# First attention phase of a five-layer kernel: all units written out, value products in halves, and all turned tiles through the three rotating banks

## The chip, the cores and the metric

One core of one Trainium2 chip runs the whole program in one launch. The metric is the device time of one execution in microseconds (us). The engines are PE (TensorE, matrix products), DVE (VectorE), ACT (ScalarE), POOL (GpSimd) and SP (SyncE, here only a DMA queue).

## The reference, cut to what matters

Four layers run one after the other. The change touches only the first, an attention over x of shape (4, 1024, 128) with a rotary embedding, 16 heads of 8 numbers, and a full softmax over 1024 keys (no mask):

```python
x = layernorm(x)
q, k, v = split(x @ w_qkv.T)              # 16 heads of 8
q, k = rope(q), rope(k)
out = softmax(q @ k.T * 8 ** -0.5) @ v    # 4 batches x 16 heads, 1024 x 1024 each
out = out @ w_out.T + b_out
```

Behind it come a local attention with its feed-forward (two layers in a loop), a middle phase, eight experts, and a second attention with the output. They are the same in both kernels.

## The kernel before, in words

Each phase is a block in which every engine has its own instruction stream. Semaphores order the streams, and a barrier closes the phase. Three pieces matter here.

**The entering phase** (`enter_phase`, ends at about 142 us) works on 8 chunks of 512 tokens: layer norm on DVE, with the square root on ACT (`root`, line 1038), turning and five products on PE, rotation on DVE and POOL, then the split of the fp32 result into three bf16 parts (`first_part` 1056 and `second_part` 1060 on ACT, `remainder` 1099 and `third_part` 1105 on DVE), and the stores of the parts to DRAM. Each chunk's stores are 16 DMA issues, 8 from SP (`store_first`) and 8 from ACT (`store_second`, line 948 for both). `chunk_turns` runs the stages as a software pipeline: in the turn t an engine does, in the order of its list, the stage (k, what) for chunk t + k. ACT's list is values_copy (1), stream_copy (2), store_second (0), first_part (1), root (3), second_part (1). `first_part` waits until the stores of the chunk two before it have landed, since it overwrites their tile.

**The first attention** (`split_attention`, 143 to 896 us) has 16 units, each one batch and four heads. A unit has 64 steps: two halves of 512 queries, times 8 chunks of 128 keys, times 4 heads. In a step PE forms shifted scores (keys by queries, 128x512, line 316) into one of three rotating banks (`stbank`, 4 to 6), and ACT takes the exponential of it into `probs` (line 387). Four steps are a group. After a group's fourth step PE forms the value products of the group before (line 326): four fp32 products, one per head, each 32 columns of the array wide, 512 query columns each, accumulated in bank 7. So that the exponentials don't overflow, the queries carry three extra rows with the negated maximum of each query. The maxima of the coming half are computed while the current one runs: 32 jobs a unit, one every two steps, each two products (line 290) into a slot of two banks (`wide`, banks 0 to 3, two slots in turn), and a DVE maximum over 1024 scores (line 417), which frees the slot. When the 16 jobs of a half are done, POOL negates and splits the maxima (lines 225 to 235), PE turns them (line 299) into a slot of `wide`, DVE copies them (line 423), and SP writes them with six DMAs into rows of Q (line 256), for which PE waits at steps 0 and 32. The finished sums of a half are copied by ACT (line 380), turned by PE in four pieces (line 306) into a slot of `wide`, and normalised from there by DVE (lines 428 and 430). So DVE works through one list of 36 jobs a unit in order, and PE may fill a slot only when the job two before has released it.

Units 0 and 15 are written out on every engine, and unit 1 on ACT. The others are loops of two units an iteration, in which the thresholds of waits and the DMA addresses are computed in registers.

Of the kernel before, what the change touches and what calls it, by code (L numbers as in the profile page):

```python
# [9 lines left out]
ALU = mybir.AluOpType  # L10
# [81 lines left out]
def split_attention(nc, sem, arena, bank, identb, identf, qk_rows, v_rows, out_rows):  # L92
# [11 lines left out]
    RING = 2 * heads  # L104
# [3 lines left out]
    FIRST = AHEAD + 1  # L108
    JOBS = WIDE + 4
    extra = {heads + 3: ("out", 1), LAG + heads: ("turn", 1), HALF + heads + 3: ("out", 0), LAG + HALF + heads: ("turn", 0)}  # L110

    def plan(first, last):

        jobs = []
        for step in range(STEPS):
            if step % 2 == 0:
                if step < LAG:
                    jobs.append((step, "max", AHEAD + step // 2))
                elif not last:
                    jobs.append((step, "next", (step - LAG) // 2))  # L120
            elif step in extra or step - 1 in extra:
                which = extra[step] if step in extra else extra[step - 1]
                if not (first and which == ("out", 1)) and not (last and which == ("turn", 0)):
                    jobs.append((step, *which))
        return [(step, n + first, kind, which) for n, (step, kind, which) in enumerate(jobs)]

    def id_of(kind, which, last=False):
        return next(n for _, n, k, w in plan(False, last) if (k, w) == (kind, which))
# [17 lines left out]
    accs = arena.f32(N)  # L146
    rden = arena.f32(2, CT * heads)
# [13 lines left out]
    s_acc = sem(name + "_acc")  # L161
    s_chain = sem(name + "_chain")
    NL = 4 * len(RUNS) + 1
    ROWS = 2 * MR

    def wide(n):

        return bank.run(2 * (n % 2), 2)

    def stbank(n):  # L170

        return bank[4 + n % 3]

    acc = bank[7]
    CHAIN = 2

    def st_free(eng, base, n, before):

        if n >= 3:
            eng.wait_ge(s_exp, base + (n - 2))  # L180
        elif before:
            eng.wait_ge(s_exp, base + (1 - before + max(j for j in range(before) if j % 3 == n % 3)))

    def slot_free(eng, base, n):

        if not isinstance(base, int) or base + n >= 2:
            eng.wait_ge(s_jobdone, base + (n - 1))

    def job_base(u):

        return u * JOBS + (FIRST - 1)

# [4 lines left out]
    with nc.Block() as block:  # L197
# [17 lines left out]
        def _(pool):  # L215
# [21 lines left out]
            negate(0, 0, HT)  # L237
            negate(1, 1, job_base(0) + next(n for _, n, k, w in plan(True, False) if (k, w) == ("max", WIDE - 1)) + 1)
            with pool.Fori(0, UNITS - 1) as v:
                negate(2 * v + 2, 0, job_base(v) + id_of("next", HT - 1) + 1)  # L240
                negate(2 * v + 3, 1, job_base(v + 1) + id_of("max", WIDE - 1) + 1)

        @block.sync
        def _(sp):
# [14 lines left out]
            def unit(u, s, following):  # L259

                if following:
                    sp.wait_ge(s_exp, u * STEPS)
                    load(sp, u + 1, 1 - s, 0)
                    load(sp, u + 1, 1 - s, 1)
                    sp.wait_ge(s_pv, u * GROUPS)
                    load_values(u + 1, 1 - s)
                rows(s, 1, job_base(u) + id_of("turn", 1, not following) + 1)
                if following:
                    rows(1 - s, 0, job_base(u) + id_of("turn", 0) + 1)
# [3 lines left out]
            rows(0, 0, HT + 2 + 1)  # L273
            sp.wait_ge(s_cleared_later, 1)
            unit(0, 0, True)
            with sp.Fori(0, UNITS // 2 - 1) as i:
                unit(2 * i + 1, 1, True)
                unit(2 * i + 2, 0, True)
            unit(UNITS - 1, 1, False)
# [3 lines left out]
        def _(pe):  # L283
            def max_scores(s, k, n, keys, wait):
# [3 lines left out]
                if keys == 0:  # L288
                    wait()
                ins = nc.tensor.matmul(wide(n)[:, CW * keys:CW * (keys + 1)],  # L290
# [5 lines left out]
            def max_transpose(u, half, n, wait):  # L296
                pe.wait_ge(s_parts, 2 * u + half + 1)
                wait()
                nc.tensor.transpose(wide(n)[:, 0:P // 2].bitcast(BF16), maxall, identb).then_inc(s_job, 1)

            def outputs(u, half, n, wait):

                pe.wait_ge(s_acc, 2 * u + half + 1)
                wait()
                for t in range(CT):
                    last = nc.tensor.transpose(wide(n)[:, P * t:P * (t + 1)],
                                               accs[:, CW * half + P * t:CW * half + P * (t + 1)], identf)
                last.then_inc(s_job, 1)

            def shifted_scores(u, s, step, first):  # L310
# [3 lines left out]
                st_free(pe, STEPS * u, step, 0 if first else STEPS)  # L314
                rows = slice(RT * r, RT * r + KP + MR)
                nc.tensor.matmul(stbank(step), K[s][rows, c // CT, hp, P * (c % CT):P * (c % CT + 1)], Q[s][rows, half, hp, :],  # L316
                                 start=True, stop=True).then_inc(s_st, 1)

            def values(u, s, g, first):

                half, c = divmod(g, TB)
                pe.wait_ge(s_exp, STEPS * u + heads * (g + 1))
                if c == 0 and not (first and half == 0):
                    pe.wait_ge(s_acc, 2 * u + half)
                for h in range(heads):
                    last = nc.tensor.matmul(acc[M * h:M * (h + 1), :], V[s][:, c, M * h:M * (h + 1)],  # L326
                                            probs[:, (heads * g + h) % RING, :],
                                            start=(c == 0), stop=(c == TB - 1), tile_position=(0, M * h))
                last.then_inc(s_pv, 1)

            def unit(u, s, first=False, last=False):
                base = job_base(u)
                jobs = plan(first, last)
                for step in range(STEPS):
                    if step % HALF == 0:
                        pe.wait_ge(s_rows[s][step // HALF], arrived(ROWS, u, s))
                    shifted_scores(u, s, step, first)
                    if step == LAG and not last:
                        pe.wait_ge(s_load[1 - s], arrived(NL, u + 1, 1 - s))
                    for at, n, kind, which in jobs:  # L340
                        def wait():
                            slot_free(pe, base, n)
                        if kind in ("max", "next") and at in (step, step - 1):
                            max_scores(s if kind == "max" else 1 - s, which, n, step - at, wait)
                        elif at == step and kind == "turn":
                            max_transpose(u + 1 - which, which, n, wait)
                        elif at == step and kind == "out":
                            outputs(u - which, which, n, wait)
                    if step % heads == heads - 1:
                        if step >= heads:  # L350
                            values(u, s, step // heads - 1, first)
                        elif not first:
                            values(u - 1, 1 - s, GROUPS - 1, False)

            pe.wait_ge(s_load[0], 16 * NL)
            n = 0
            for k in range(AHEAD):
                for keys in range(2):
                    max_scores(0, k, n, keys, lambda: slot_free(pe, 0, n))
                n += 1  # L360
                if k == HT + 1:
                    max_transpose(0, 0, n, lambda: slot_free(pe, 0, n))
                    n += 1
            unit(0, 0, first=True)
            with pe.Fori(0, UNITS // 2 - 1) as i:
# [3 lines left out]
            values(UNITS - 1, 1, GROUPS - 1, False)  # L369
            n = len(plan(False, True))  # L370
            outputs(UNITS - 1, 1, n, lambda: slot_free(pe, job_base(UNITS - 1), n))

        @block.scalar
        def _(act):
            def outputs(u, half, earlier):

                if earlier:
                    act.wait_ge(s_job, job_base(u - 1 + half) + id_of("out", half) + 1)
                act.wait_ge(s_pv, GROUPS * u + TB * (half + 1))
                nc.scalar.activation(accs[:, CW * half:CW * (half + 1)], acc, ACT.Copy).then_inc(s_acc, 1)  # L380

            def unit(u, second=False, first=False):
                for n in range(STEPS):
                    act.wait_ge(s_st, STEPS * u + n + 1)
                    if n >= RING or not first:
                        act.wait_ge(s_pv, GROUPS * u + n // heads - 1)
                    nc.scalar.activation(probs[:, n % RING, :], stbank(n), ACT.Exp, scale=scale)\  # L387
                        .then_inc(s_exp, 1)
                    if n == heads and not first:
                        outputs(u - 1, 1, not second)  # L390
# [2163 lines left out]
```

## Time and profile before

| | |
|---|---|
| runs | 2752.72 us median of 3 (2749.09 to 2753.55) |
| profiled execution | 2740.82 us, span 2739.1 us |
| PE, DVE, ACT, POOL busy | 82%, 60%, 52%, 27% |
| entering phase | ends at about 142 us |
| first attention | 143 to 896 us |

The span is from the first to the last instruction of the profiled execution. Busy time of PE comes from modelled ends of pipelined products. In the code a unit is one of 16, a half is half of a unit, and each half has one turned maximum copy (line 423). The time from one such copy to the next is the pace of the phase.

### The profile page before, as it was taken

Reading aid. Unit: us, or ns where it says so; the run is one execution under the profiler, and the core shown is the slowest. Engines: PE = TensorE matmul, PEld = TensorE weight load, DVE = VectorE, ACT = ScalarE, POOL = GpSimd, SP = SyncE. Lnnn points to the kernel's source line nnn. Section 1 sums busy time; section 2 is a strip of 40 time slices with the busy share of each in tenths; the row PEclk is TensorE's granted clock in tenths of the full one; section 3 lists DMA queues with packets and bytes.
Section 4 is the critical chain, followed back from the end, with each engine's and each line's share of the span. In section 5 each row is a group of like instructions: output and inputs, shape, how many; then the busy total and the mean of one; then the engine's idle time right before and its main releaser. Section 6 shows DMA issues by size and latency. Waiting matters only on the chain. (4 is left out here: it accounts for less than half of the span.)

```text
span 2739.1 us, 55070 instructions
## 1 busy us (share of the span) xinstructions
PE 2255.2 (82%) x17268; PEld 1001.4 (37%) x17268; DVE 1653.4 (60%) x2416; ACT 1429.9 (52%) x2876; POOL 728.5 (27%) x878
## 2 busy tenths in 40 slices
PE   4369888888888699977599996673379999999995
PEld 2112222222222376754367773441243222222224
DVE  5479888888885477745477754443025555555542
ACT  1227777777777367752276662251124444444442
POOL 2100000000000578742387861101300101010125
PEclk8669999999999799998899998896688999999998
DMA  4511010101010222222222212286240111111113
GB/s 130 160 47 31 30 39 20 39 20 39 20 39 1 67 53 51 53 49 73 75 50 52 54 43 68 76 224 177 91 113 24 47 33 36 46 46 41 28 34 84
DMA packets 202870, 164.72 MB, mean 60 GB/s; under 512 B 55610, under 2 KB 173300, under 8 KB 202484
## 3 DMA queue, kind: packets, MB, share of 16 engines
q1 hardware_dynamic: 193944, 153.34, 20.7%
q10 hardware_dynamic: 6748, 5.69, 0.8%
q0 software_dynamic: 2048, 4.20, 0.6%
q8 instruction: 53, 0.87, 0.1%
q14 instruction: 77, 0.63, 0.1%
HBM read 90.92 MB, written 54.53 MB: 53 GB/s over the span
## 5 line engine op out<-in xcount | busy, mean ns | idle before, releaser
L417 DVE TENSOR_REDUCE arena<-banks 128x1 f32<-128x1024 f32 x512 | 606.5, 1220 | 87.8 <-PE banks L290 75.2
L387 ACT ACTIVATE arena<-banks 128x512 f32<-128x512 f32 x1024 | 535.8, 603 | 198.2 <-PE banks L316 197.9
L778 DVE TENSOR_REDUCE arena<-banks 128x1 f32<-128x1024 f32 x256 | 312.9, 1224 | 284.3 <-PE banks L640 284.3
L755 ACT ACTIVATE arena<-banks 128x512 f32<-128x512 f32 x512 | 278.0, 595 | 355.2 <-PE banks L676 355.2
L290 PE MATMUL banks<-arena 48*128 48x512 bf16 x1024 | 341.4, 399 | 64.2 <-DMA arena<-qk 37.4
L316 PE MATMUL banks<-arena 51*128 51x512 bf16 x1024 | 318.0, 387 | 57.8 <-ACT arena L387 56.0
L640 PE MATMUL banks<-arena 32*128 32x512 f32 x1024 | 297.2, 670 | 14.1 <-DMA arena<-qk 12.2
L669 PE MATMUL banks<-arena 32*128 32x512 f32 x1024 | 300.6, 647 | 0.0
L686 PE MATMUL banks<-arena 128*64 128x512 f32 x1024 | 276.6, 619 | 0.0
L326 PE MATMUL banks<-arena 128*32 128x512 f32 x2048 | 276.3, 612 | 0.1
L316 PEld LDWEIGHTS banks<-arena 51*128 51x128 bf16 x1024 | 77.6, 94 | 376.4 <-ACT arena L387 344.4
L1265 POOL TENSOR_TENSOR arena<-arena 128x16 f32<-128x16 f32 x64 | 186.4, 2912 | 68.9 <-DVE arena L1469 67.9
L225 POOL TENSOR_TENSOR arena<-arena 128x16 f32<-128x16 f32 x32 | 7.0, 219 | 666.0 <-DVE arena L417 666.0
L1259 POOL TENSOR_TENSOR arena<-arena 128x1024 f32<-128x1024 f32 x64 | 151.3, 2363 | 56.7 <-issue 45.2
L669 PEld LDWEIGHTS banks<-arena 32*128 32x128 f32 x1024 | 85.3, 185 | 208.2 <-ACT arena L755 201.4
L593 POOL TENSOR_TENSOR arena<-arena 128x8 f32<-128x8 f32 x32 | 6.5, 203 | 539.2 <-DVE arena L778 539.2
L1295 PE MATMUL banks<-arena 128*128 128x512 f32 x256 | 129.5, 630 | 14.7 <-DVE arena L1489 9.8
L1434 ACT ACTIVATE arena<-banks,arena 128x128 f32<-128x128 f32 x512 | 139.7, 402 | 0.4 <-DVE arena L1495 0.4
L1269 POOL TENSOR_TENSOR arena<-arena 128x1024 f32<-128x1024 f32 x64 | 121.9, 1904 | 19.0 <-PE banks L1312 17.4
L290 PEld LDWEIGHTS banks<-arena 48*128 48x128 bf16 x1024 | 76.1, 94 | 138.9 <-DVE arena L417 93.4
L1448 ACT ACTIVATE arena<-banks 128x512 f32<-128x512 f32 x64 | 38.3, 598 | 143.6 <-PE banks L1367 143.6
L676 PE MATMUL banks<-arena 3*128 3x512 bf16 x512 | 107.0, 380 | 0.0
(218 smaller groups left out, 3431.9 us busy)
## 6 DMA issues: line engine op xcount, KB each, us to landing
arena<-arena SPq DMA_DIRECT2D x128, 132.0 KB, 2.3
v<-arena SPq DMA_DIRECT2D x64, 256.0 KB, 3.3
arena<-v SPq DMA_DIRECT2D x32, 512.0 KB
arena<-qk SPq DMA_DIRECT2D x62, 256.0 KB
qk<-arena SPq DMA_DIRECT2D x64, 128.0 KB, 2.4
stream<-arena SPq DMA_DIRECT2D x24, 256.0 KB, 2.3
arena<-qk SPq DMA_DIRECT2D x62, 96.0 KB
arena<-in_L_attn_x SPq DMA_DIRECT2D x16, 256.0 KB, 3.6
```

Of the source, the lines that this page charges most:

```text
L290: ins = nc.tensor.matmul(wide(n)[:, CW * keys:CW * (keys + 1)], Q[s][RT * r:RT * r + KP, half, hp, P * t:P * (t + 1)], K[s][RT * r:RT * r ...
L316: nc.tensor.matmul(stbank(step), K[s][rows, c // CT, hp, P * (c % CT):P * (c % CT + 1)], Q[s][rows, half, hp, :], start=True, stop=True).t ...
L326: last = nc.tensor.matmul(acc[M * h:M * (h + 1), :], V[s][:, c, M * h:M * (h + 1)], probs[:, (heads * g + h) % RING, :], start=(c == 0), s ...
L387: nc.scalar.activation(probs[:, n % RING, :], stbank(n), ACT.Exp, scale=scale)\
L417: nc.vector.tensor_reduce(rowmax[half][:, at:at + 1], wide(n), AX.X, ALU.max).then_inc(s_jobdone, 1)
L640: ins = nc.tensor.matmul(wide(n)[:, CW * keys:CW * (keys + 1)], Q[s][rows, at:at + P], K[s][rows, CW * keys:CW * (keys + 1)], start=True, ...
L669: nc.tensor.matmul(stbank(n), K[s][at:at + hd, P * c:P * (c + 1)], Q[s][at:at + hd, CW * half:CW * (half + 1)], start=True, stop=False, ti ...
L686: last = nc.tensor.matmul(acc[M * h:M * (h + 1), :], V[s][:, c, M * h:M * (h + 1)], probs[:, step_of(h, c) % RING, :], start=(c == 0), sto ...
L755: nc.scalar.activation(probs[:, n % RING, :], stbank(n), ACT.Exp, scale=scale).then_inc(s_exp, 1)
L778: nc.vector.tensor_reduce(rowmax[half][:, h, t:t + 1], wide(n), AX.X, ALU.max).then_inc(s_jobdone, 1)
L1259: nc.gpsimd.tensor_tensor(rot, t1, t2, ALU.add).then_inc(s["rot"], 1)
L1265: nc.gpsimd.tensor_tensor(rnorm, clipped, power, ALU.pow).then_inc(s["rn"], 1)
```

## The change

- In `split_attention` every engine's loop over units is a Python loop: all 16 units are written out, so that every threshold and address is a constant.
- The value products of a group are issued in two parts of 256 query columns, at two odd steps: part 0 three steps after the group's last step of scores has been issued, part 1 two steps later. `probs` holds 16 steps in place of 8.
- Turned maxima and turned outputs go through the rotating banks of the shifted scores. A list `entries` puts four of them between the 64 steps (68 entries a unit). ACT copies them out (maxima into `maxrows`, outputs into a new tile `turned`), and DVE normalises from `turned`. DVE's list has only the 32 maxima and the two normalisations, and `wide` holds nothing but maxima jobs.
- POOL waits for the turn of the half before, and ACT copies the finished sums one step later.
- In `enter_phase` ACT's list has `root` ahead of `first_part`, and `store_second` at its end.

```diff
-    RING = 2 * heads
+    RING = 4 * heads
...
-    extra = {heads + 3: ("out", 1), LAG + heads: ("turn", 1), HALF + heads + 3: ("out", 0), LAG + HALF + heads: ("turn", 0)}
...
+    beside = {2 * heads + 1: ("out", 1), LAG + heads + 1: ("turn", 1), HALF + 2 * heads + 1: ("out", 0),
+              HALF + LAG + heads + 1: ("turn", 0)}
+    TURNS = STEPS + len(beside)
+
+    def entries(first, last):
+
+        list_ = [("turn", 0)] if first else []
         for step in range(STEPS):
...
+            list_.append(("step", step))
+            if step in beside and not (first and beside[step] == ("out", 1)) and not (last and beside[step] == ("turn", 0)):
+                list_.append(beside[step])
+        return list_
...
+    def ring_free(eng, u, e, first):
+
+        if e >= 3:
+            eng.wait_ge(s_exp, TURNS * u + (e - 2))
...
     SP
-                sp.wait_ge(s_jobdone, done)
+                sp.wait_ge(s_exp, done)
...
     PE
-            def max_transpose(u, half, n, wait):
+            def max_transpose(u, half, e):
                 pe.wait_ge(s_parts, 2 * u + half + 1)
-                wait()
-                nc.tensor.transpose(wide(n)[:, 0:P // 2].bitcast(BF16), maxall, identb).then_inc(s_job, 1)
...
+                nc.tensor.transpose(stbank(e)[:, 0:P // 2].bitcast(BF16), maxall, identb).then_inc(s_st, 1)
...
+            def values(u, s, g, part, first, last):
 
                 half, c = divmod(g, TB)
...
+                cols = slice(CW // 2 * part, CW // 2 * (part + 1))
                 for h in range(heads):
...
+                    ins = nc.tensor.matmul(acc[M * h:M * (h + 1), cols], V[s][:, c, M * h:M * (h + 1)],
+                                           probs[:, (heads * g + h) % RING, cols],
...
+                    shifted_scores(s, which, e)
...
+                    k = AHEAD + which // 2
+                    if k < WIDE:
+                        max_scores(u, s, k, which % 2)
+                    elif not last:
+                        max_scores(u + 1, 1 - s, k - WIDE, which % 2)
+                    g, at = divmod(which - 7, heads)
+                    if at % 2 == 0:
+                        part = at // 2
+                        if g >= 0:
+                            values(u, s, g, part, first, last)
...
-            with pe.Fori(0, UNITS // 2 - 1) as i:
+            for i in range(UNITS // 2 - 1):
...
     ACT
+                elif kind == "turn":
...
+                    nc.scalar.activation(maxrows[which], stbank(e)[:, 0:P // 2].bitcast(BF16), ACT.Copy).then_inc(s_exp, 1)
+                else:
...
+                    nc.scalar.activation(turned[:, CW * which:CW * (which + 1)], stbank(e), ACT.Copy).then_inc(s_exp, 1)
...
-                    if n == heads and not first:
-                        outputs(u - 1, 1, not second)
...
+                    if (kind, which) == ("step", heads + 1) and not first:
+                        collect(u - 1, 1)
...
     DVE
+            def outputs(u, half, done):
+                dve.wait_ge(s_exp, done)
+                out = turned[:, CW * half:CW * (half + 1)].rearrange("p (t h m) -> p t h m", t=CT, h=heads)
...
     enter_phase
-            chunk_turns(act, ((1, values_copy), (2, stream_copy), (0, store_second), (1, first_part), (3, root), (1, second_part)))
+            chunk_turns(act, ((1, values_copy), (2, stream_copy), (3, root), (1, first_part), (1, second_part), (0, store_second)))
```

## Rows read from the trace of the kernel before

**Rows 1.** The page, busy tenths in 40 slices of 68.5 us

```profile
PE   4369888888888699977599996673379999999995
...
PEclk8669999999999799998899998896688999999998
```

**Rows 2.** A stretch of 100 us: PE, PEld, DVE, ACT, POOL busy, clock, DMA share, GB/s

```profile
500.00:600.00 100.00, 85.64 (x599) 21.91 (x597) 87.88 (x86) 76.56 (x149) 6.54 (x30) 1.00 0.09 27
```

**Rows 3.** Line 423, the copies of turned maxima: ns min/median/max, first and last start

```profile
L423 DVE COPY arena<-banks x32: 211/214/225, 173.7 to 865.9; 128x128 bf16<-128x128 bf16 x32
```

**Rows 4.** Timeline of DVE in a loop unit: start, length, idle before and releaser

```profile
495.47 0.24 DVE L428 RECIPROCAL arena<-banks 128x16 f32<-128x16 f32 x1
495.88 0.29 DVE L430 TENSOR_TENSOR arena<-banks,arena 128x128 f32 x1 [0.17 <-DVE arena L428]
496.73 4.83 DVE L417 TENSOR_REDUCE arena<-banks 128x1 f32<-128x1024 f32 x4 [0.56 <-PE banks L290]
501.80 3.57 DVE L417 TENSOR_REDUCE arena<-banks 128x1 f32<-128x1024 f32 x3 [0.24 <-PE banks L290]
505.29 0.21 DVE L423 COPY arena<-banks 128x128 bf16<-128x128 bf16 x1
506.07 1.23 DVE L417 TENSOR_REDUCE arena<-banks 128x1 f32<-128x1024 f32 x1 [0.56 <-PE banks L290]
```

**Rows 5.** Timeline of PE and ACT, one undisturbed group of four steps

```profile
500.00 1.07 PE L326 MATMUL banks<-arena 128*32 128x512 f32 x8
...
501.00 0.39 PE L316 MATMUL banks<-arena 51*128 51x512 bf16 x1
...
501.23 0.38 PE L316 MATMUL banks<-arena 51*128 51x512 bf16 x1
...
501.50 2.07 ACT L387 ACTIVATE arena<-banks 128x512 f32<-128x512 f32 x4 [0.41 <-PE banks L316]
...
502.16 0.39 PE L316 MATMUL banks<-arena 51*128 51x512 bf16 x1 [0.15 <-ACT arena L387]
...
502.48 1.07 PE L326 MATMUL banks<-arena 128*32 128x512 f32 x8
```

**Rows 6.** Timeline of DVE: before the first step, and in the written-out code

```profile
152.57 21.16 DVE L417 TENSOR_REDUCE arena<-banks 128x1 f32<-128x1024 f32 x18 [6.33 <-PE banks L290]
...
199.22 9.54 DVE L417 TENSOR_REDUCE arena<-banks 128x1 f32<-128x1024 f32 x8 [0.34 <-PE banks L290]
```

**Rows 7.** Timeline: turned outputs and maxima, POOL's last step, SP's six row DMAs

```profile
535.81 2.06 ACT L387 ACTIVATE arena<-banks 128x512 f32<-128x512 f32 x4 [1.67 <-PE banks L316]
...
539.74 0.66 PE L306 MATMUL banks<-arena 128*128 128x128 f32 x4 [0.49 <-DVE arena L417]
...
503.12 0.22 POOL L235 TENSOR_TENSOR arena<-arena 128x16 bf16<-128x16 f32 x1
...
504.21 0.23 PE L299 MATMUL banks<-arena 128*128 128x128 bf16 x1
...
483.52 4.04 SPq L256 DMA_DIRECT2D arena<-arena  x6
```

**Rows 8.** Timeline of ACT at the end of the last unit

```profile
888.85 2.06 ACT L387 ACTIVATE arena<-banks 128x512 f32<-128x512 f32 x4 [0.40 <-PE banks L316]
891.32 2.06 ACT L387 ACTIVATE arena<-banks 128x512 f32<-128x512 f32 x4 [0.40 <-PE banks L316]
```

**Rows 9.** Timeline of the entering phase, one turn

```profile
59.55 0.18 DVE L862 RECIPROCAL arena<-arena 128x4 f32<-128x4 f32 x1 [6.03 <-ACT arena L1038]
...
64.54 5.37 SPq L948 DMA_DIRECT2D qk<-arena  x8
65.65 4.68 ACTq L948 DMA_DIRECT2D qk<-arena  x8
...
72.90 1.06 ACT L1056 ACTIVATE arena<-arena 128x1024 bf16<-128x1024 f32 x1 [8.82 <-DMA qk<-arena]
...
74.15 0.18 DVE L862 RECIPROCAL arena<-arena 128x4 f32<-128x4 f32 x1 [5.63 <-ACT arena L1038]
```

More of the change, by code:

```diff
@@ L235, in negate, with both @@
                 nc.gpsimd.tensor_tensor(maxparts[:, 2, :], rest[:, 2, :], zeros, ALU.subtract).then_inc(s_parts, 1)
[L237 to L241, printed above, removed]
+            def both(u):
+                for half in range(2):
+                    if later(u):
+                        pool.wait_ge(s_st, TURNS * (u - 1) + number("turn", 1 - half) + 1)
+                    elif half:
+                        pool.wait_ge(s_st, 1)
+                    negate(2 * u + half, half, WIDE * u + HT * (half + 1))
+            both(0)
+            for v in range(UNITS - 1):
+                both(v + 1)
         @block.sync
@@ L331, in unit @@
+                ins.then_inc(s_pv, 1)
             def unit(u, s, first=False, last=False):
[L332 to L338, printed above, removed]
-                        pe.wait_ge(s_load[1 - s], arrived(NL, u + 1, 1 - s))
[L340 to L351, printed above, removed]
@@ L364, in _ @@
             unit(0, 0, first=True)
[L365 removed]
+            for i in range(UNITS // 2 - 1):
                 unit(2 * i + 1, 1)
@@ L394, in _ @@
             act.wait_ge(s_cleared, 2)
             load(act, 0, 0, 1)
-            unit(0, first=True)
-            unit(1, second=True)
-            with act.Fori(0, UNITS // 2 - 1) as i:
-                unit(2 * i + 2)
-                unit(2 * i + 3)
-            outputs(UNITS - 1, 1, True)
+            unit(0, 0, first=True)
+            for i in range(UNITS // 2 - 1):
+                unit(2 * i + 1, 1)
+                unit(2 * i + 2, 0)
+            unit(UNITS - 1, 1, last=True)
+            collect(UNITS - 1, 1)
@@ L431, in outputs @@
                     dst.rearrange("p a t (h d) -> p (a t) h d", d=hd), out[:, :, :, 0:hd],
-                    rd.unsqueeze(3).broadcast_to([P, CT, heads, hd]), ALU.mult).then_inc(s_jobdone, 1)
-            def unit(u, s, first=False, last=False):
-                base = job_base(u)
-                for _, n, kind, which in plan(first, last):
-                    dve.wait_ge(s_job, base + n + 1)
-                    if kind in ("max", "next"):
-                        maxima(u if kind == "max" else u + 1, which, n)
-                    elif kind == "turn":
-                        of = u + 1 - which
-                        rows(of, s if which else 1 - s, which, n, not (first and which))
-                    else:
-                        outputs(u - which, which, n)
@@ L446, in _, with unit @@
-            n = 0
-            for k in range(AHEAD):
-                dve.wait_ge(s_job, n + 1)
-                maxima(0, k, n)
-                n += 1
-                if k == HT + 1:
-                    dve.wait_ge(s_job, n + 1)
-                    rows(0, 0, 0, n, False)
-                    n += 1
-            unit(0, 0, first=True)
-            with dve.Fori(0, UNITS // 2 - 1) as i:
+                    rd.unsqueeze(3).broadcast_to([P, CT, heads, hd]), ALU.mult).then_inc(s_norm, 1)
+            def unit(u, first=False, last=False):
+                for step in range(0, STEPS, 2):
+                    k = AHEAD + step // 2
+                    if k < WIDE:
+                        maxima(u, k)
+                    elif not last:
+                        maxima(u + 1, k - WIDE)
+                    if step == 3 * heads and not first:
+                        outputs(u - 1, 1, TURNS * u + number("out", 1) + 1)
+                    if step == HALF + 3 * heads:
+                        outputs(u, 0, TURNS * u + number("out", 0, first, last) + 1)
@@ L464, in _ @@
-            dve.wait_ge(s_job, job_base(UNITS - 1) + n + 1)
-            outputs(UNITS - 1, 1, n)
+            unit(UNITS - 1, last=True)
+            outputs(UNITS - 1, 1, TURNS * (UNITS - 1) + len(entries(False, True)) + 1)
     arena.at = mark
```

186 lines of the change are left out of this document (89 added, 97 removed).

## The prediction

> **What bounds the kernel now.** I read the page first: PE is busy for most of the slices in which the first attention runs, and its clock is at 2.4 GHz there but for a few dips [rows 1]. A busy PE means little where products overlap, so the stretches come next: in 100 us DVE is busy 88, ACT 77, with almost no DMA [rows 2]. The pace is best read at the copies of turned maxima, one in each half: 32 from 173.7 to 865.9 us, so 692.2 / 31 = 22.33 us a half [rows 3]. This is what the change can shorten.
>
> Then the timelines, for what sets the pace. DVE needs 4.83 us for four maxima, 1.20 apart when nothing holds it (each lasts 1.23, two overlap a little). But it isn't full: a turned maximum costs it the time from 505.37 (501.80 + 3.57) to 506.07, 0.70 us for a copy of 0.21; a turned output from 495.55 to 496.73, 1.2 us for 0.53 of work. After each it waits 0.56 us for PE, since the list is in order and the slot that held the turned tile held back the maxima behind it [rows 4]. PE and ACT have a rhythm of their own: the value products start at 500.00 and again at 502.48, 2.47 us a group. In it the products hold PE for 1.00 us (500.00 to 501.00), no new scores are formed, and ACT, which has only 2.07 us of exponentials, waits 0.41 [rows 5]. The same 2.47 us stands at the end of the last unit (888.85 to 891.32, wait 0.40), where DVE has no maxima at all [rows 8]. So today two things tie at about 2.45 us a group: DVE's two maxima (2.4) and the ring PE to ACT that the long value products interrupt. Eight groups are 19.8 us; the other 2.5 us of a half are the turned tiles, the end of ACT's loop (an idle of 1.67 us against the usual 0.41, once in two units [rows 7]), and the clock's dips.
>
> **Turned tiles through the rotating banks.** DVE loses the copy and both waits for PE. It keeps 16 maxima and one normalisation a half. For the maxima I take the distance in code that is already written out: 8 in 9.54 us, (9.54 - 1.22) / 7 = 1.19 [rows 6]. The lower bound is the stretch before the first step, (21.16 - 1.22) / 17 = 1.17 [rows 6]; the upper is today's group, 2.47 / 2 = 1.23 [rows 5]. The normalisation stays 0.24 + 0.17 + 0.29 = 0.70 [rows 4]. So DVE needs 16 x 1.19 + 0.70 = 19.7 us a half (19.4 to 20.4). ACT takes the work over: one copy of 512 columns, about a step of its 0.49 (2.07 for four, each 0.6, overlapping [rows 5]), and one of maxima, about 0.2 like DVE's [rows 3]. Its half is 32 x 0.49 + 0.5 (sums) + 0.5 + 0.2 = 16.9 us, far below DVE's, so the copies cost nothing except as a delay of 0.5 us to the exponentials behind them. What hides that: three banks; a bank is used again after 0.5 us from product to exponential, 0.6 of exponential and 0.05 back, 1.15 us, and three steps last 1.8.
>
> **Value products in halves.** Now PE. Two steps are two pairs of products (a score product and a maxima product run beside each other, 0.23 from pair to pair, 0.32 from the last pair to the value products, 502.16 to 502.48 [rows 5]) and one part of the value products. No row shows a part of 256 columns. Eight records of 512 take 1.00; half the columns halve 0.85 to 0.91 of it, and what is fixed, about 0.1, stays, so I take 0.55 to 0.57. The bounds are 0.50 (exactly half) and 1.00 (columns don't matter). The fp32 products of 128 columns, four in 0.66 [rows 7], say that the time does follow the columns, so I stay near the low end. Two steps of PE are then 0.23 + 0.32 + 0.57 = 1.12 us, against DVE's 1.19: DVE stays the bound, but by 0.07 only. Over a half PE has 16 x 1.12 + 0.7 (outputs, 0.66 [rows 7]) + 0.2 + drains = 19.1 against 19.7. A part begins only when its exponentials are long done (four steps earlier), so it adds no wait; the wider `probs` is the cover for that. When PE has outputs between two steps it comes 0.7 late, of which the second slot of maxima covers about 0.4. I add 0.35 a half for this and for ACT's copies: 20.1 us a half.
>
> The change of shape between row pairs and column groups costs the gap of 0.32 against 0.23 [rows 5] once a group today, and twice after. The Trainium skill (TensorEngine Tiling (Array Packing), Key Properties) says that changing the tiling mode drains TensorE, which speaks against twice as many changes. The trace agrees with about 0.1 us for each way; the 1.12 above has both in it, and without the drain it would be near 0.95.
>
> **Written out.** The end of ACT's loop goes, 1.26 us (1.67 - 0.41 [rows 7]) seven times, as do the register instructions between waits; both are inside the 22.33, and the 1.19 is from code without them. The Trainium skill (Runtime: NRT & Kernel Launch, Instruction fetch mechanics) holds that straight code is streamed ahead and a taken branch costs a fetch. The trace agrees with the branch's 1.67 us idle.
>
> **The six row DMAs.** They must land before step 32 or 64. Now POOL's last step ends at 503.34, PE turns at 504.21, and DVE's copy ends at 505.50 [rows 4, 7]. After, PE's turn comes as early in the steps, ACT's copy ends about 0.7 after it, SP needs 4.04 [rows 7] and the landing about 1: 5.8 us. PE gets to the step about 0.3 + 10 x 0.6 = 6.3 after the turn. It fits by half a microsecond. If it is late, score and maxima products both wait.
>
> **Entering phase.** A turn lasts 14.60 us (59.55 to 74.15). The circle is: norm, SP's stores (64.54 + 5.37 = 69.91), their landing (`first_part` starts at 72.90), then `root`, then norm. DVE has been waiting 5.63 us for `root` [rows 9]. With `root` ahead the norm doesn't wait for landing. What remains: 13.35 us from norm to `first_part` in the next turn, 1.06, and DVE's own 8.97 (14.60 - 5.63) until the norm after it, 23.4 us in two turns, 11.7 each; I take 12. Four such turns give 4 x 2.6 = 10.4, the one before about 4. But ACT's 8 stores (4.68 [rows 9]) now come behind `second_part`, and at the end two chunks' stores follow one another on ACT: about 4.5 back. Net 10 us, with 0 and 18 as bounds (0 if the DMA engines are what is slow, 18 without the loss at the end).
>
> **Sum.** Half: 20.1, and 0.3 for the clock's dips and the slow start that are in the 22.33 as well, 20.4. 31 x (22.33 - 20.4) = 60 us. The last unit's 12 groups without maxima go from 2.47 [rows 8] to PE's 2 x 1.12 = 2.24, -3, against +1 for one more part and ACT's copy at the end: 2 us. Entering phase 10. In all 72 us of the profiled 2740.8 us; its span is 1.7 less. The median of the runs, 2752.7, lies 12 above that execution, and I take the gain off the median: 2681 us. A measurement of this kernel tells about 0.2% (5 us) from no change.
>
> **Rivals.** (a) Chance 0.22: the tie isn't broken. PE comes late again and again by its in-order waits for both ACT and DVE, and a group stays at 2.47: 8 x 2.47 + 0.3 + 1.0 + 0.3 = 21.4 us a half. 31 x 0.93 = 29, plus 12: 2712. For it: PE's margin is 0.07 us in 1.19. Against it: each ring alone has slack.
> (b) Chance 0.10: the row DMAs land late by half a microsecond in each half, 31 x 0.5 = 15 us back: 2696. Against it: today no DMA wait shows, and the maxima have their second slot.
> (c) Chance 0.05, slower: a part of the value products costs nearly as much as the whole. At a part of 0.76 us PE needs 1.31 in two steps and 22.1 in a half, which is today's pace; above it the kernel loses. At 1.00: 16 x 1.55 + 1.1 + 0.3 = 26.2 a half, +120 - 12, so 2861. Against it: [rows 7].
> (d) Chance 0.02: written-out code starves PE of instructions often enough to give all back, 2752. Against it: unit 0, written out today, runs at 1.19 [rows 6].
> The forecast has 0.61. Its own range, from 19.5 us (entering phase 18) to 20.9 (0), is 2653 to 2716. Cases (a) and (b) lie in or at its edge, so 2652 to 2718 leaves out about 0.2. Faster: 0.61 + 0.22 + 0.10 = 0.93; same 0.02; slower 0.05.
>
> **What would show it.** Copies of turned maxima (now on ACT) 20 to 20.5 us apart; maxima 1.19 apart with idle only behind outputs; a part of value products near 0.57; ACT without its 0.41 waits; no wait for the row DMAs; norms in the entering phase 12 us apart. The forecast is wrong if PE's pair plus part comes to more than 1.2, or if DVE still waits for line 290 in each group.

## The result, and the profile after

The changed kernel takes 2640.97 us (median of 4, 2638.38 to 2643.96) against 2750.9 beside it (median of 4): a ratio of 0.9604, 95% interval 0.9583 to 0.9626. The forecast was 2681 us with a range of 2652 to 2718. The direction was right, but the gain is 110 us where 72 were forecast, and the time lies below the range. Beside later runs of the kernel before (median 2742.9) the changed kernel took 2640.9, a gain of 102 us; the first base stood high.

The page of the changed kernel, busy tenths in slices of 66 us. In the slices that lie wholly in the first attention (the fourth to the twelfth) PE reads 9 now, where [rows 1] has mostly 8. The clock reads 9 in these slices in both kernels. The two dips of the kernel before are too short for this row: its stretches 600 to 700 us and 800 to 857 us have a granted clock of 0.97 and 0.94, and in the changed kernel every stretch from 200 to 765 us has 1.00:

```profile
PE   4489999999995999965999968660879999999995
...
PEclk8769999999997999987999989785869999999997
```

A stretch of 100 us (PE, PEld, DVE, ACT, POOL busy, clock, DMA share, GB/s). DVE is at 96 where it had 88 [rows 2], ACT at 94 where it had 77:

```profile
400.00:500.00 100.00, 97.83 (x1017) 26.73 (x1019) 96.41 (x93) 94.06 (x181) 6.51 (x30) 1.00 0.18 41
```

The copies of turned maxima, now line 389 on ACT (ns min/median/max, first and last start). From the first to the last copy, (765.1 - 158.6) / 31 = 19.56 us a half, against 22.33 [rows 3] and 20.4 forecast:

```profile
L389 ACT ACTIVATE arena<-banks x32: 277/280/283, 158.6 to 765.1; 128x128 bf16<-128x128 bf16 x32
```

DVE's timeline in the changed kernel (start, length, idle before and releaser), the answer to [rows 4]:

```profile
465.53 2.35 DVE L433 TENSOR_REDUCE arena<-banks 128x1 f32<-128x1024 f32 x2 [0.47 <-PE banks L286]
467.80 0.24 DVE L439 RECIPROCAL arena<-arena 128x16 f32<-128x16 f32 x1
468.08 0.29 DVE L441 TENSOR_TENSOR arena<-arena 128x128 f32<-128x128 f32 x1
468.29 14.79 DVE L433 TENSOR_REDUCE arena<-banks 128x1 f32<-128x1024 f32 x13
483.39 1.23 DVE L433 TENSOR_REDUCE arena<-banks 128x1 f32<-128x1024 f32 x1 [0.31 <-PE banks L286]
485.08 2.36 DVE L433 TENSOR_REDUCE arena<-banks 128x1 f32<-128x1024 f32 x2 [0.47 <-PE banks L286]
```

Thirteen maxima in a row take 14.79 us, (14.79 - 1.22) / 12 = 1.131 from one to the next. That is the new number: the means in the rows of the kernel before were 1.17 and more. Idle time is left only around the turned outputs, 0.31 and 0.47 shown, and the normalisation adds 0.49 (from 1.131 to 1.62 between the maxima on its sides: 465.53 + 1.14 to 468.29) in place of 0.70.

PE's timeline, two steps, the answer to [rows 5]. A part of the value products holds PE from 475.87 to 476.44, 0.57 us; pairs are 0.23 apart and the part follows the last pair by 0.31. Two steps are 1.11 us (475.87 to 476.98), for which the prediction had 1.12:

```profile
475.87 0.64 PE L321 MATMUL banks<-arena 128*32 128x256 f32 x8
476.44 0.39 PE L309 MATMUL banks<-arena 51*128 51x512 bf16 x1
...
476.67 0.38 PE L309 MATMUL banks<-arena 51*128 51x512 bf16 x1
...
476.98 0.42 PE L321 MATMUL banks<-arena 128*32 128x256 f32 x4
```

ACT's timeline. The wait of 0.41 in each group is gone; what is left stands beside the copy of the sums (line 398), of the turned outputs (line 393) and, not in these lines, of the turned maxima:

```profile
456.44 5.51 ACT L382 ACTIVATE arena<-banks 128x512 f32<-128x512 f32 x10
461.84 0.60 ACT L398 ACTIVATE arena<-banks 128x512 f32<-128x512 f32 x1
462.32 1.11 ACT L382 ACTIVATE arena<-banks 128x512 f32<-128x512 f32 x2
463.58 1.09 ACT L382 ACTIVATE arena<-banks 128x512 f32<-128x512 f32 x2 [0.16 <-PE banks L309]
464.96 0.60 ACT L393 ACTIVATE arena<-banks 128x512 f32<-128x512 f32 x1 [0.29 <-PE banks L300]
```

The entering phase, the answer to [rows 9]. `root` (1038) starts as soon as its input is there (ACT had been idle for 0.40 us), DVE waits 0.26 us for it where it had waited 5.63, and the reciprocals stand at 65.73 and 77.21, 11.5 us apart (the four after the first short ones: 11.2, 13.4, 11.5, 12.7) in place of 14.6:

```profile
65.42 0.20 ACT L1038 ACTIVATE arena<-arena 128x4 f32<-128x4 f32 x1 [0.40 <-DVE arena L845]
65.73 0.18 DVE L862 RECIPROCAL arena<-arena 128x4 f32<-128x4 f32 x1 [0.26 <-ACT arena L1038]
66.07 1.06 ACT L1056 ACTIVATE arena<-arena 128x1024 bf16<-128x1024 f32 x1 [0.44 <-DMA qk<-arena]
...
77.21 0.18 DVE L862 RECIPROCAL arena<-arena 128x4 f32<-128x4 f32 x1 [0.26 <-ACT arena L1038]
```

The profiled executions differ by 98.5 us (2740.8 to 2642.3). It is accounted for: the first copy of turned maxima comes 15.0 us earlier (173.7 to 158.6), the 31 distances save 85.8 (692.2 to 606.4), the stretch from the last copy to the end of the phase 2.2, and the unchanged phases behind are 4.6 us longer. (The differences are of unrounded times.) That last term has nothing to do with the change: over the thirteen kernels profiled these same phases took between 1839 and 1847 us.

### The profile page after: what moved, and what is told of

Same layout as the page of the kernel before. It is cut to its first block and busy times, and to the rows that moved or that the text cites. A ratio compares the mean times of both kernels' runs of the same rounds, so it can differ in the third digit from the quotient of the medians.

```text
span 2640.5 us, 55722 instructions
## 1 busy us (share of the span) xinstructions
PE 2250.8 (85%) x19316; PEld 1014.2 (38%) x19316; DVE 1631.1 (62%) x2384; ACT 1468.2 (56%) x2940; POOL 727.8 (28%) x878
## 5 line engine op out<-in xcount | busy, mean ns | idle before, releaser
L433 DVE TENSOR_REDUCE arena<-banks 128x1 f32<-128x1024 f32 x512 | 589.1, 1214 | 30.0 <-PE banks L286 29.1
L382 ACT ACTIVATE arena<-banks 128x512 f32<-128x512 f32 x1024 | 552.2, 598 | 36.3 <-PE banks L309 26.8
L778 DVE TENSOR_REDUCE arena<-banks 128x1 f32<-128x1024 f32 x256 | 312.9, 1224 | 285.5 <-PE banks L640 285.5
L755 ACT ACTIVATE arena<-banks 128x512 f32<-128x512 f32 x512 | 277.9, 595 | 356.7 <-PE banks L676 356.7
L286 PE MATMUL banks<-arena 48*128 48x512 bf16 x1024 | 323.3, 395 | 33.8 <-DMA arena<-qk 29.0
L321 PE MATMUL banks<-arena 128*32 128x256 f32 x4096 | 327.6, 392 | 13.3 <-ACT arena L398 13.3
L321 PEld LDWEIGHTS banks<-arena 128*32 128x32 f32 x4096 | 81.7, 108 | 219.9 <-issue 115.7
L309 PEld LDWEIGHTS banks<-arena 51*128 51x128 bf16 x1024 | 65.1, 93 | 206.4 <-ACT arena L382 174.2
L1269 POOL TENSOR_TENSOR arena<-arena 128x1024 f32<-128x1024 f32 x64 | 121.8, 1904 | 19.1 <-PE banks L1312 17.4
L1448 ACT ACTIVATE arena<-banks 128x512 f32<-128x512 f32 x64 | 38.3, 598 | 144.0 <-PE banks L1367 144.0
L1358 PEld LDWEIGHTS banks<-arena 128*64 128x64 f32 x2048 | 70.4, 137 | 96.3 <-issue 91.6
```

The source lines that it names most:

```text
L286: ins = nc.tensor.matmul(wide(k)[:, CW * keys:CW * (keys + 1)], Q[s][RT * r:RT * r + KP, half, hp, P * t:P * (t + 1)], K[s][RT * r:RT * r ...
L309: nc.tensor.matmul(stbank(e), K[s][rows, c // CT, hp, P * (c % CT):P * (c % CT + 1)], Q[s][rows, half, hp, :], start=True, stop=True).then ...
L321: ins = nc.tensor.matmul(acc[M * h:M * (h + 1), cols], V[s][:, c, M * h:M * (h + 1)], probs[:, (heads * g + h) % RING, cols], start=(c == ...
L382: nc.scalar.activation(probs[:, which % RING, :], stbank(e), ACT.Exp, scale=scale).then_inc(s_exp, 1)
L433: nc.vector.tensor_reduce(rowmax[half][:, at:at + 1], wide(k), AX.X, ALU.max).then_inc(s_jobdone, 1)
L778: nc.vector.tensor_reduce(rowmax[half][:, h, t:t + 1], wide(n), AX.X, ALU.max).then_inc(s_jobdone, 1)
```

## The experiments

Each kernel ran beside the kernel before, whose median was 2743.9 beside the two entering-phase kernels, the written-out one and the one with whole products; 2745.2 beside the loops, the two with less work and the moved normalisation; and 2742.9 beside the last two and the changed kernel again. The ratio is estimated from all runs, so it can differ a little from the quotient of two medians. "Half" is the mean distance of the 32 copies, as above.

| kernel | us | ratio to before, interval | half |
|---|---|---|---|
| before | | | 22.33 |
| changed, again | 2640.9 | 0.9626 (0.9611 to 0.9641) | 19.55 |
| changed, entering phase old | 2653.1 | 0.9676 (0.9653 to 0.9699) | 19.56 |
| before, entering phase new | 2733.3 | 0.9978 (0.9959 to 0.9998) | 22.33 |
| before, written out | 2717.5 | 0.9914 (0.9894 to 0.9935) | 21.56 |
| changed, whole value products | 2694.1 | 0.9826 (0.9805 to 0.9846) | 21.20 |
| changed, with loops | 2685.9 | 0.9787 (0.9759 to 0.9815) | 21.02 |
| changed, half of DVE's maxima work | 2626.8 | 0.9558 (0.9533 to 0.9583) | 19.23 |
| changed, less of PE's value products | 2657.9 | 0.9671 (0.9645 to 0.9697) | 19.85 |
| changed, normalisation moved | 2634.5 | 0.9595 (0.9574 to 0.9617) | 19.38 |
| changed, first part later | 2644.1 | 0.9640 (0.9621 to 0.9659) | 19.69 |
| changed, both moves | 2636.3 | 0.9611 (0.9596 to 0.9626) | 19.42 |

### The entering phase alone, from both sides

```diff
-((1, values_copy), (2, stream_copy), (3, root), (1, first_part), (1, second_part), (0, store_second))
+((1, values_copy), (2, stream_copy), (0, store_second), (1, first_part), (3, root), (1, second_part))
```

> The changed kernel with the entering phase's ACT list as it was (store_second third, root behind first_part). Theory: the order alone took the wait for the stores' landing out of the norm's circle. The norms' reciprocals go back to 14.6 us apart (89.9 to 103.2 us for the last of them), the first attention keeps its 19.5 us a half, and the kernel is about 15 us slower than the changed one: 2656. Rival: most of the 15 us earlier start comes from something else (launch, DMA engines), and undoing the order costs under 5 us: below 2646.

> The kernel before with the new ACT list in the entering phase alone. Theory: 15 us faster than before, 2736, with all of it gone by the first maximum and nothing changed after it. Rival: the gain is partly given back at the loads of the first attention, which then collide with the last stores: 5 to 10 us faster, 2741 to 2746.

Undone in the changed kernel it costs 12 us (2653.1 against 2641), and the norms are back at 14.4 to 14.7: between theory and rival, and nearer the theory. Put into the kernel before it saves 11 us by the medians (2743.9 to 2733.3) and 6 by the ratio (its interval allows 0.5 to 11), because four of its ten runs took 2742 to 2747. That is the rival's size and not the theory's 15. The rival's reason, loads that collide with the last stores, was not tested. The first maximum moved by 12.6 to 15 us in single executions, so the 15.0 of the first profile was at the upper end.

### Written out, and nothing else

```diff
-            with pe.Fori(0, UNITS // 2 - 1) as i:
+            for i in range(UNITS // 2 - 1):
```

(the same on ACT, DVE, SP and POOL)

> The kernel before with all units of the first attention written out, and nothing else. Theory: the seven ends of ACT's loop (1.26 us each) and the register instructions between waits go, all halves take the 21.5 us that the written-out unit 0 shows: 31 x 0.8 = 25 us faster, 2726. Rival A: only the loop ends count, 9 us, 2742. Rival B: written-out code starves an engine of instructions, and it is no faster or slower than before.

26 us faster, 0.77 us a half, as the theory said. The copies by which the half is measured (line 423 on DVE there):

```profile
L423 DVE COPY arena<-banks x32: 212/214/224, 173.1 to 841.6; 128x128 bf16<-128x128 bf16 x32
```

### Whole value products in the changed kernel

```diff
-                cols = slice(CW // 2 * part, CW // 2 * (part + 1))
+                cols = slice(0, CW)
...
-                ins.then_inc(s_pv, 1)
+                ins.then_inc(s_pv, 2)
...
-                    if at % 2 == 0:
-                        part = at // 2
+                    if at == 0:
+                        part = 0
```

> The changed kernel with the value products of a group whole (512 columns, at the step of part 0), all else as changed. Theory: the halves are what broke the tie. With 1.00 us of value products in one piece the ring of three banks runs dry once a group, ACT waits 0.4 us again, a group takes 2.47 us and a half 20.7 to 21: 31 x 1.3 = 40 us slower than the changed kernel, 2680. Rival: moving the turned tiles off DVE and the written-out code did it all; PE saves two drains a group (2.0 us in place of 2.2), DVE's maxima set the pace, and the kernel is as fast as the changed one or faster, 2635 to 2645.

The halves are the largest part of the change: without them 53 us are lost, more than the 40 expected, since the distances without them are 21.20. ACT waits for PE in each group again, and a group takes 2.39 us (402.54 - 400.15). ACT's timeline in this kernel:

```profile
400.15 2.06 ACT L380 ACTIVATE arena<-banks 128x512 f32<-128x512 f32 x4 [0.33 <-PE banks L309]
402.54 2.06 ACT L380 ACTIVATE arena<-banks 128x512 f32<-128x512 f32 x4 [0.33 <-PE banks L309]
```

So a half goes from 22.33 to 21.56 by writing out, to 21.20 by the turned tiles (with the wider ring of `probs` and the later waits of POOL and ACT, which weren't told apart), to 19.56 by the halves: 24, 11 and 51 us. The sizes hold for this order of steps.

### Who sets the pace: half of DVE's work, less of PE's

The first kernel leaves out keys 512 to 1023 in each maximum; the second leaves out a part of the value products in six of the eight groups of a half.

```diff
-                nc.vector.tensor_reduce(rowmax[half][:, at:at + 1], wide(k), AX.X, ALU.max)...
+                nc.vector.tensor_reduce(rowmax[half][:, at:at + 1], wide(k)[:, 0:CW], AX.X, ALU.max)...
```

> The changed kernel with each maximum taken over 512 of the 1024 scores, so that DVE has half the work. Theory: PE takes over as the bound at once, since it is only 0.024 us behind in two steps: 16 x 1.107 + 0.3 + 0.9 = 18.9 us a half, 31 x 0.6 = 18 us faster than the changed kernel, about 2622. Rival: PE follows DVE with its own slack and falls to 1.0 us for two steps or less when DVE is out of the way: 2600 or less.

```diff
+                if part and 0 < c < TB - 1:
+                    return
                 cols = slice(CW // 2 * part, CW // 2 * (part + 1))
...
-                ins.then_inc(s_pv, 1)
+                ins.then_inc(s_pv, 2 if 0 < c < TB - 1 else 1)
```

> The changed kernel with part 1 of the value products left out for 6 of the 8 groups of a half (the sums of half the queries are then incomplete), so PE has about 0.6 us less in three quarters of the groups. Theory: in the changed kernel DVE is the bound again, at 1.131 us from maximum to maximum, and PE only delays it for a few steps around a turned output. Undisturbed distances stay at 1.131, the waits behind outputs shrink, and a half takes 18.7 to 19.0: 31 x 0.6 = 20 us faster than the changed kernel, about 2620. Rival: PE sets the pace (its own two steps are 1.107 and it is busy 97%), and with a lighter PE the distances fall to 1.07 or below: 2590 or less.

With half of DVE's work a half is 19.23, only 0.33 less, where the theory had 18.9. The maxima then mostly start 1.107 apart (441.75 to 442.86) and wait for PE each time; DVE's timeline in this kernel:

```profile
441.75 0.69 DVE L433 TENSOR_REDUCE arena<-banks 128x1 f32<-128x512 f32 x1 [0.41 <-PE banks L286]
442.86 0.69 DVE L433 TENSOR_REDUCE arena<-banks 128x1 f32<-128x512 f32 x1 [0.42 <-PE banks L286]
```

So PE's own two steps are 1.107, whoever waits. With a lighter PE the undisturbed distances stay at 1.131, the theory's floor, which shows that 1.131 is DVE's own. About half of the halves (16 of 31) took 19.26 to 19.27 us, more than the 18.7 to 19.0 expected, since DVE still waits 0.47 to 0.75 us at a time around the turned outputs. The kernel as a whole, however, got slower than the changed one by 17 us, which neither theory had. The reason stands in its stretches (columns as in [rows 2]):

```profile
500.00:600.00 100.00, 89.92 (x767) 25.64 (x763) 96.59 (x93) 90.92 (x181) 6.77 (x32) 0.98 0.11 28
...
700.00:800.00 100.00, 92.08 (x668) 23.88 (x664) 69.57 (x69) 83.36 (x164) 5.22 (x24) 0.81 0.06 15
800.00:820.00 20.00, 11.95 (x65) 2.79 (x64) 0.55 (x2) 8.53 (x17) 1.63 (x7) 0.50 0.10 32
```

PE has idle time in it, and its granted clock falls to 1.2 GHz in several short stretches and for the whole end of the phase, which the changed kernel passes at 2.4. From the last copy to the end of the phase this kernel takes 38.1 us against 28.4, and its mean half of 19.85 makes 9 us more. That the idle time is the cause is the reading that fits, not shown apart.

The first kernel answers another question too. Before the first step it gives pairs of maxima 1.82 us apart (139.32 to 141.13), where the full maxima of [rows 6] come at 2.35 for two. The difference is 0.53, just what one maximum became shorter (1.22 to 0.69). A slot's round trip was what those 1.17 us measured, at PE's low clock there (granted 0.50 from 139 to 157 us), and not DVE:

```profile
139.32 1.29 DVE L433 TENSOR_REDUCE arena<-banks 128x1 f32<-128x512 f32 x2 [6.00 <-PE banks L286]
141.13 1.29 DVE L433 TENSOR_REDUCE arena<-banks 128x1 f32<-128x512 f32 x2 [0.53 <-PE banks L286]
```

### The loops back

```diff
-            for i in range(UNITS // 2 - 1):
+            with pe.Fori(0, UNITS // 2 - 1) as i:
```

(the same on DVE and SP; on ACT and POOL from unit 2 on)

> The changed kernel with the loops over units back on every engine (ACT's over units 2 to 13, the others' over 1 to 14). Theory: register instructions and ACT's loop end fall on a kernel whose PE has 0.024 us to spare in two steps: the loop ends cost 6 x 1.5 us and the registers as much again: 15 to 25 us slower than the changed kernel, 2655 to 2665. Rival: the halves and the wider ring hide the register work, and only the loop ends show: under 10 us, below 2650.

45 us, about twice the theory's, and far more than the 26 us that writing out brings in the kernel before. PE's timeline shows why, at the end of an iteration:

```profile
457.78 0.64 PE L322 MATMUL banks<-arena 128*32 128x256 f32 x8
461.63 0.38 PE L310 MATMUL banks<-arena 51*128 51x512 bf16 x1 [3.21 <-issue]
```

Here PE stands still for 3.2 us with nothing to wait for. Of the two queues that fetch instructions, q8 is taken to be PE's, since its packets grow with PE's products (from 4.8 in 100 us in the written-out kernel before to 8.0 in the changed one); no view names its engine. From 400 to 500 us (packets, MB, share) it has this in the kernel with loops:

```profile
q8 instruction: 10, 0.16, 0.7%
```

and this in the changed kernel:

```profile
q8 instruction: 8, 0.13, 0.5%
```

Straight code fetches nearly as much, and the changed kernel has no such stall between 175 and 790 us: fetching by itself costs PE nothing here, the jump back does. In the same stretch the kernel before has no fetch on q8, and only this on the other:

```profile
q14 instruction: 5, 0.04, 0.1%
```

The halves double the records of value products, and the iteration of two units no longer stays with PE, as it did before the change. The kernel with loops fetches 45 packets of 16 KiB on q8 in five iterations (289 to 718 us), 144 KiB each. The Trainium skill (Runtime: NRT & Kernel Launch, Instruction fetch mechanics) gives PE 128 KiB of instruction memory refilled in blocks of 16 KiB; the trace agrees with 16 KiB a packet, and by the page's figure 144 KiB don't fit. The same section lets a taken branch wait for a fetch when its target is not in the current window of two pages. The 3.2 us agree with that, but the kernel before does not: the same two units, written out, fetch about 66 KiB there, far more than two pages, and its loop has no packet on q8 from 300 to 850 us. Here the measurement decides: a loop of that size stayed with PE. That the 3.2 us are the fetch of the jump's target is argued from these packets and not shown by itself.

PE takes the jump back six times (seven iterations), and the stalls are 3.05 to 3.25 us, 19 us in all. Each is followed by a fall of the granted clock to 1.2 GHz for 3 to 7 us, in which a part of the value products and its pairs take longer (columns as in [rows 2]):

```profile
462.50:465.90 3.40, 3.40 (x24) 0.47 (x16) 2.34 (x2) 1.87 (x5) 0.00 (x0) 0.50 0.40 106
```

The six halves with such a jump take 24.2 to 25.1 us, where the changed kernel has 19.55, so stall and clock together are 29 of the 45 us. The five halves in which ACT jumps back take 21.4 to 21.6, 10 us more in all. The rest, which would be register work, was not told apart. Writing out and halving therefore belong together.

### The idle time around turned outputs

The changed kernel itself, timed beside the two kernels with a later first part:

> The changed kernel itself, on the chip and beside the runs of the next two. 2638 to 2645, 19.5 us a half, maxima 1.131 apart.

```diff
...
-                    if step == 3 * heads and not first:
+                    if step == 2 * heads and not first:
+                        outputs(u - 1, 0, TURNS * (u - 1) + number("out", 0) + 1)
+                    if step == HALF + 2 * heads and not first:
                         outputs(u - 1, 1, TURNS * u + number("out", 1) + 1)
-                    if step == HALF + 3 * heads:
+                    if step == HALF + 3 * heads and last:
...
```

> The changed kernel with DVE's normalisation of a half moved by half a unit, to two steps before the next turned outputs instead of two steps behind their own. Theory: PE comes about 0.7 us late at a turned output and DVE idles 0.3 and 0.47 us there; the 0.49 us of normalisation, put just ahead, fill that idle time. A half falls from 19.5 to 19.05: 31 x 0.45 = 14 us faster than the changed kernel, about 2626. Rival: PE's lateness is only passed on, the idle time reappears where the normalisation was, and nothing changes: 2640.

```diff
-                    if at % 2 == 0:
+                    late = (which - 8) % HALF == 0
+                    if late:
+                        g, at = (which - 8) // heads, 0
+                    if late or (at % 2 == 0 and (which - 7) % HALF):
```

> The changed kernel with part 0 of a half's first group one step later, behind one more pair of products. Theory: in a half PE waits 0.43 us for ACT's copy of the sums before that part; the pair fills 0.23 of it, PE reaches the turned outputs earlier, and a half falls by 0.1 to 0.25: 3 to 8 us faster than the changed kernel, 2633 to 2638. Rival: DVE's 1.131 sets the pace there as well, and nothing changes: 2641.

> Both: the normalisation half a unit later, and the first part one step later. Theory: with the normalisation out of the way a half is PE's own 19.2 us (the same as with half of DVE's work), so here the pair pays in full: 19.0 us, 2627. Rival: two cures for one idle time, no better than the first alone: 2634.

Moving the normalisation brings 0.17 us a half and 6 us, a third to a half of what was expected. The half then stands at 19.38. The mean holds a slow first half (23.3 in this execution); the undisturbed halves go from 19.43 to 19.15, where the kernel with a light DVE has 19.16. From there PE is the bound, so the rest of the normalisation could not be hidden. DVE's timeline in it has the normalisation just ahead of the late maxima:

```profile
466.31 17.27 DVE L434 TENSOR_REDUCE arena<-banks 128x1 f32<-128x1024 f32 x15
483.89 1.22 DVE L434 TENSOR_REDUCE arena<-banks 128x1 f32<-128x1024 f32 x1 [0.31 <-PE banks L286]
485.03 0.24 DVE L440 RECIPROCAL arena<-arena 128x16 f32<-128x16 f32 x1
485.31 0.29 DVE L442 TENSOR_TENSOR arena<-arena 128x128 f32<-128x128 f32 x1
```

It is the fastest of the kernels that leave no work out, but its interval touches that of the changed kernel; the two were not timed side by side. The later first part brings nothing, alone or with the other.

## Why the prediction was wrong, point by point

**The distance of maxima is the step that failed.** The prediction took 1.19 us as what DVE needs, called 1.17 the lower bound, and so had DVE as the engine that bounds the half. DVE's own distance is 1.131, and both rows measured something else. The 1.17 was a slot's round trip, as the light DVE showed. The 1.19 was the pace of the ring of PE and ACT in written-out code. In the kernel before ACT waited for PE in each group of those very maxima of [rows 6], and a group took 203.75 - 201.36 = 2.39 us, two maxima of 1.19:

```profile
201.36 2.06 ACT L387 ACTIVATE arena<-banks 128x512 f32<-128x512 f32 x4 [0.33 <-PE banks L316]
203.75 2.07 ACT L387 ACTIVATE arena<-banks 128x512 f32<-128x512 f32 x4 [0.33 <-PE banks L316]
```

The single starts of these maxima are 1.14 and 1.25 apart in turn, so DVE waited in every group for the ring that the change was to make faster. In the timeline it looks busy all the same: a record is 1.22 long where the engine can start one every 1.131, so a wait of up to 0.09 shows as no idle time, and the 0.12 before every second maximum here leaves a gap of 0.03, which a merged row doesn't print. A bound must come from a stretch in which the engine is known to be the limit, and the prediction's rows had none for DVE. This term is worth 16 x 0.06 x 31 = 29 us, and it made the range's lower end too high as well.

**The other terms of the half.** The normalisation costs 0.49, not 0.70 (its last overlap was left out, and the chain's wait of 0.17 shrinks to 0.04 in written-out code): 6 us. The disturbances by turned outputs and ACT's copies were put at 0.35; 19.43 (the mean of the undisturbed halves) - 16 x 1.131 - 0.49 leaves 0.84, so 15 us the other way. The clock's dips and the slow start were put at 0.3 and are 0.13, 5 us. The dips are not in [rows 1], which the prediction names for them; the trace of the kernel before has two, of 7 us each. Together 20.4 becomes 19.56, 26 us.

**Value products in halves.** Right, by size too: 0.57 for a part, 1.11 for two steps against 1.12, with the change of shape in it. The claim that DVE stays the bound is right only between the turned outputs (1.131 against 1.107). Over a whole half PE needs 19.2 and DVE 18.6 (16 x 1.131 + 0.49), so PE is the heavier; the prediction had these as 19.1 and 19.7.

**Turned tiles, written out.** The idle time that DVE lost to copies went as described, and the written-out pace of 21.56 is close to what unit 0 had shown (21.4). The prediction counts the end of ACT's loop seven times; the loop runs seven times and jumps back six (ACT's loop takes in unit 15, and POOL's all units but 0; the description of the kernel before calls both ends written out on every engine). What was missed is the tie of written-out code and halves on PE (3.2 us and a fall of the clock at each loop end otherwise). It changes no term, since both were made.

**Row DMAs.** They came in time but for four halves, in which PE waited for them 1.9 us in all, 0.8 at most. The margin of half a microsecond was about right. **Entering phase.** 10 forecast net; 12 and 6 to 11 by the two timed pairs, 15 in the profiled execution. The circle of 11.7 to 12 us held on average (11.2, 13.4, 11.5 and 12.7 have the mean 12.2). The upper bound of 18 doesn't follow from its own terms: without the loss at the end they give 10.4 + 4 = 14.4. With that, 31 x 2.53 + 2 + 14.4 off 2752.7, the lower end of the range would be 2658.

**The rivals.** (a), a tie that stays at 2.47 a group, is refuted by ACT's missing waits. (c) by the part's 0.57. (d) by the 26 us of the written-out kernel. (b), half a microsecond lost in each half, did not occur.

**The base.** The gain was worked out against the profiled 2740.8 and taken off the median of 2752.7. Later medians of the kernel before were 2743 to 2751, so the three runs shown stood high, and some of the missing distance lies here: from 2740.8 the same sum would have given 2669, with 2640 as its lower end, right at the measured time. So the 40 us between forecast and result are 26 from the half, 5 from the entering phase and 12 from the base, less 5 by which the phases behind happened to be longer: 38. On that base the time would have fallen on the edge of the range, with the same step wrong.

## What to carry to other kernels

Before a row is taken as an engine's rate, make sure that the engine waits for nothing there. Records that overlap hide waits shorter than the overlap, so compare single starts and not the mean of a merged row. If they alternate, as 1.14 and 1.25 did here, another engine sets the pace. When a ring of few buffers ties a long product, an activation and a reduction, cutting the longest indivisible piece of the in-order engine can be worth more than all the work taken off the others (here 53 us, about half of the gain). A cut that multiplies instructions can outgrow what an engine's loop holds, so look at the fetch queues before keeping the loop.

## What was not expected of the hardware

Leaving out three eighths of PE's value work made the kernel 17 us slower, about 10 of them at a clock of 0.50 at the end of the phase. PE's loop end cost 3.2 us and a fall of the clock in one kernel; in the kernel before, whose loop fetches nothing on q8 from 300 to 850 us, PE has no such stall. And a maximum of 1024 scores is recorded as 1.21 to 1.22 us but can start every 1.131.
